# Moving subtractions and rotations ahead of attention from GpSimd to VectorE in an adaLN block on eight cores

## Chip, cores and metric

The kernel runs on one Trainium2 chip as one program on 8 cores. The metric is the device time in microseconds (us) of the slowest core. The engines are named as in the profile: PE is TensorE (PEld its weight loads), DVE is VectorE, ACT is ScalarE, POOL is GpSimd, SP is SyncE, which here only issues transfers.

## What is computed

One transformer block on 2048 tokens of width 1024, modulated by a vector `c`:

```python
mod = (silu(c) @ wmod).reshape(1, 6, 1, -1)            # sa, ca, ga, sb, cb, gb
h = layernorm(x) * (1 + ca) + sa
x = x + ga * attention(h, Wq, Wk, Wv, Wo)              # 32 heads of 32, 8 key/value heads, rotary, causal
h = layernorm(x) * (1 + cb) + sb
x = x + gb * ffn(h, route_w, A, Bw)                    # top-1 of 8 low-rank experts
```

`ga` and `gb` are first pushed away from zero to at least 0.25 in size. All is float32.

## The kernel before

**Split products.** A float32 product is made of three products of a rounded and a remaining part (high by high, high by low, low by high), because the PE reads a rounded float32 (`F32R`). So each operand is split: ACT copies it into the rounded format, the high part, and another engine subtracts that from the original, the low part.

**Work ahead of attention.** Each core computes keys and values for all 2048 tokens, and queries for its own 256. The tokens come as 4 chunks of 512 (`NCH`), each as 4 quarters of the width (`QPI`), so there are 16 token quarters `q`. A quarter, 128 x 1024, is loaded from `x_t` into a ring of 3 (`raw`, `load_raw`), ACT writes the high part into a ring of 6 (`split`, `split_hi`, L578), and POOL the low part (`split_lo` of POOL, L1122, the instruction at L1125), which counts `xlo_done`. PE waits for `xlo_done` in `keys` (L1247), ACT in `copy_own` (L595). In the program of POOL the load of quarter `q + 2` follows the subtraction of quarter `q` and a wait for `xlo_done >= q`. Quarters 16 to 23 are those of `Wq`: they are split by ACT (L589) and DVE (`split_lo` of DVE, L767, L765), and 16 to 18 are loaded by POOL, 19 to 23 by SP.

**Layernorm.** Its mean and its factor 1/std are not applied to the tokens. DVE takes statistics of the natural rows (`row_stats`, L786; one tile of 128 rows each, loaded by SP into a ring of 3, `load_rows`), and `norms` (L792) makes factors of four tiles. PE turns them (`turn_stats`, L1220, in the middle of `keys(n)` for n > 0), ACT and DVE split them (`stat_leading`, `stat_rows`), and PE ends the keys with them (`finish_keys`, L1253, which counts `qk_ready`). The factor goes into the tables of sines and cosines (`scale_trig`, L836).

**Rotation.** A post `p` is half a chunk of keys (0 to 7) or a quarter of the query heads (8 to 11). DVE multiplies it by cosines and sines (`rope_products`, L844; L851, L852), POOL adds and subtracts the products (`rotate`, L1139; two instructions of 128 x 256, L1142 and L1143), ACT makes the high part (`rope_hi`, L622), DVE the low part (`rope_lo`, L854; L857), and SP stores both (`store_split`, L442) to DRAM, from where attention loads its stacks.

**Modulation.** 48 pieces of 512 KB of `wmod` go through a ring of 3 (`load_mod`, SP). DVE takes the product of each with `c` and its sum (`modulate`, L755; L760). The first 8 give the scale that the high and low parts of the weights need (`ca1`, L911), the next 8 the shift, the others gates and the second norm.

**Order.** All orders are written out by hand. For chunk n DVE does: `rope_products(2n)`, rows, `rope_products(2n + 1)`, two tiles of rows, `rope_lo(2n)`, one modulation, rows, `norms(n + 1)`, `rope_lo(2n + 1)`, two modulations, `stat_rows`, two `scale_trig`, three modulations, and then `rope_products(2n + 2)`. POOL does `rotate(2n)`, `rotate(2n + 1)`, and then four quarters; where the profile speaks of the start of chunk n below, it is the first `rope_products` of it. PE does `values(n, 0..3)`, then `keys(n + 1)`, which end the chunk: `qk_ready`. After 4 chunks come the queries, then 8 groups of heads of attention (score maxima, exponentials, values), the output projection and the feed-forward part. POOL adds probabilities there (L1191).

The waits of the two steps that move, as they stand before:

```python
pool.wait_ge(hi_done, q + 1)          # split_lo
...
pool.wait_ge(xlo_done, q)             # then load_raw(q + RAW_RING - 1)
...
pool.wait_ge(by_ready, p + 1)         # rotate
wait_past(pool, rot_lo_ready, p)
```

Of the kernel before, what the change touches and what calls it, by code (L numbers as in the profile page):

```python
# [189 lines left out]
def build_program(nc, io, out):  # L190
# [16 lines left out]
    with ctx:  # L207
# [543 lines left out]
        def _(dve):  # L751
# [20 lines left out]

            def newton(v, s, a0, a1, a2, dst):
# [79 lines left out]

            def rope_lo(p):  # L854
                dve.wait_ge(rot_hi_ready, p + 1)
                wait_past(dve, split_out[p % 2], stored(p // 2))
                nc.vector.tensor_tensor(rot_lo[:, p % 2], rot[:], rot_hi[:, p % 2].bitcast(F32), ALU.subtract).then_inc(rot_lo_ready, 1)  # L857
# [50 lines left out]
            for i in range(KT):  # L908
                modulate(i)
            dve.wait_ge(wm_used, KT)  # L910
# [8 lines left out]
            for t in range(TPC):  # L919
                if t:  # L920
                    row_stats(t - 1)
                modulate(KT + 2 * t)
                modulate(KT + 2 * t + 1)
            dve.wait_ge(zeros_ready, 1)
# [23 lines left out]
            for n in range(NCH):  # L948
                rope_products(2 * n)
                if n + 1 < NCH:  # L950
                    tile = (n + 1) * TPC
                    row_stats(tile)
                    rope_products(2 * n + 1)
                    row_stats(tile + 1)
                    row_stats(tile + 2)
                    rope_lo(2 * n)
# [3 lines left out]
                    rope_lo(2 * n + 1)  # L960
                    more_modulation(2)
                    stat_rows(n + 1)
                    scale_trig(2 * n + 2)
                    scale_trig(2 * n + 3)
                    more_modulation(MOD_PER_CHUNK - 3)
                else:
                    split_lo(XQ)
                    more_modulation(1)
                    rope_products(2 * n + 1)
                    split_lo(XQ + 1)  # L970
                    more_modulation(1)
                    rope_lo(2 * n)
                    more_modulation(1)
                    rope_lo(2 * n + 1)
                    scale_trig(2 * NCH)
# [8 lines left out]
            rope_products(2 * NCH)  # L984
            more_modulation(1)
# [18 lines left out]
            rope_products(2 * NCH + 1)  # L1004
            bias_rows(2)
# [7 lines left out]
            rope_products(2 * NCH + 2)  # L1013
            dve.wait_ge(gate_turned, 1)
# [8 lines left out]
            for t in range(STEPS):  # L1023
# [3 lines left out]
                if t == 1:  # L1027
                    rope_products(POSTS - 1)
                if t == LAST_POST + 1:
# [91 lines left out]
        def _(pool):  # L1121
            def split_lo(q):  # L1122

                pool.wait_ge(hi_done, q + 1)
                nc.gpsimd.tensor_tensor(split[:, q % SPLIT_RING, 1], raw[:, q % RAW_RING], split[:, q % SPLIT_RING, 0].bitcast(F32),  # L1125
                                        ALU.subtract).then_inc(xlo_done, 1)
                if q:

                    pool.wait_ge(xlo_done, q)
                    if q == 1:  # L1130

                        pool.wait_ge(wm_used, KT - 2)
                        load_raw(RAW_RING - 1)
                    load_raw(q + RAW_RING - 1)

            def load_raw(q):
                pool.dma_start(raw[:, q % RAW_RING], raw_source(q)).then_inc(raw_in[q % RAW_RING], 16)

            def rotate(p):  # L1139
                pool.wait_ge(by_ready, p + 1)  # L1140
                wait_past(pool, rot_lo_ready, p)
                nc.gpsimd.tensor_tensor(rot[:, 0], by_cos[:, 0], by_sin[:, 1], ALU.subtract)  # L1142
                nc.gpsimd.tensor_tensor(rot[:, 1], by_sin[:, 0], by_cos[:, 1], ALU.add).then_inc(rot_ready, 1)  # L1143
# [6 lines left out]
            for q in range(QPI + 2):  # L1150
                split_lo(q)
            for n in range(NCH):
                rotate(2 * n)
                rotate(2 * n + 1)
                for q in range((n + 1) * QPI + 2, min(XQ, (n + 2) * QPI + 2)):
                    split_lo(q)
                if n == NCH - 2:
                    pool.wait_ge(xlo_done, XQ)
# [442 lines left out]
```

## Time and profile before

| what | value |
|---|---|
| runs | 466.43, 467.5, 468.54 us; median 467.5 us |
| profiled execution | 469.97 us |
| its span, slowest core (core 0) | 468.1 us |
| spans of the cores | 448.3 to 468.1 us |
| busy in the span of core 0 | PE 376.3, PEld 270.7, DVE 315.5, ACT 160.7, POOL 200.6 us |
| DMA | 75.58 MB, mean 161 GB/s |

The profiled execution is one run of its own and took 2.5 us longer than the median; 1.9 us of its time lie around the span of core 0. The profile gives busy time by engine, by 40 slices of the span and by group of instructions, the idle time ahead of each and what ended it ("<-"), and a chain of work that ended last. A busy share says only how full an engine is, not whether the end waits for it.

### The profile page before, as it was taken

How to read it: one execution, taken by the hardware profiler on the slowest of the kernel's cores; microseconds unless marked ns; L12 is line 12 of the kernel's file. 1: busy time of each engine (PE TensorE's matmuls, PEld its weight loads, DVE VectorE, ACT ScalarE, POOL GpSimd, SP SyncE). 2: the span in 40 equal slices, each digit the busy share in tenths (PEclk: the TensorE clock that was granted, in tenths of full speed). 3: DMA queues.
4: the chain of work that ended last, by engine and by line, in shares of the span. 5: the costliest groups of instructions: out<-in, count | busy, mean ns of one | idle time of the engine just before them, and what ended most of it. 6: DMA issues, size and time to landing. Idle time of an engine off the chain costs nothing.

```text
span 468.1 us, 8323 instructions; the slowest of 8 cores (448.3 to 468.1 us)
## 1 busy us (share of the span) xinstructions
PE 376.3 (80%) x3305; PEld 270.7 (58%) x3305; DVE 315.5 (67%) x625; ACT 160.7 (34%) x273; POOL 200.6 (43%) x141
## 2 busy tenths in 40 slices
PE   3009635699959988979678987999999999899986
PEld 2008602678828854858355845665656656567864
DVE  1749563998879786877557578777787777510384
ACT  2123302042033142052221062645556555543221
POOL 1415410174445350341110074778686876976200
PEclk9999955599968979988865688999999999979998
DMA  7999996788879947875794121814405131010202
GB/s 166 296 255 271 288 275 226 218 284 252 228 267 239 297 129 237 224 230 169 175 317 110 50 86 47 239 42 109 120 30 148 39 111 48 3 47 1 91 1 90
DMA packets 29799, 75.58 MB, mean 161 GB/s; under 512 B 3632, under 2 KB 13120, under 8 KB 28864
## 3 DMA queue, kind: packets, MB, share of 16 engines
q1 hardware_dynamic: 27024, 65.08, 46.6%
q0 software_dynamic: 2736, 9.96, 8.5%
q8 instruction: 26, 0.43, 0.4%
q14 instruction: 13, 0.11, 0.1%
HBM read 67.65 MB, written 7.35 MB: 160 GB/s over the span
## 4 chain that ended last, share of the span: by engine, by line
PE 38%; DVE 12%; DMA 8%; issue 6%; POOL 2%; ACT 1%; SPq 1%; DVEq 0%; ACTq 0%; POOLq 0%
PE psum_banks L1328 11%; PE psum_banks L1369 7%; PE psum_banks L1346 7%; PE psum_banks L1452 5%; DVE products L760 3%; DMA wmod_ring<-in_wmod_t 3%; PE psum_banks L1234 3%; PE psum_banks L1384 2%; DMA q_split<-rotated_lo 2%; DMA x_rows<-in_x_rows 2%; POOL prob_sums L1191 1%; DVE psum_banks L874 1%; PE psum_banks L1350 1%; DVE part_max L877 1%; DVE rotated_lo L857 1%
## 5 line engine op out<-in xcount | busy, mean ns | idle before, releaser
L708 ACT ACTIVATE probs<-psum_banks 128x1024 f32<-128x1024 f32 (+6 forms) x112 | 74.4, 686 | 94.7 <-PE psum_banks L1350 90.3
L760 DVE CUSTOM_DVE_ANT_0 products<-wmod_ring,c_rows 128x1024 f32<-128x1024 f32 x48 | 81.8, 1704 | 35.8 <-DMA wmod_ring<-in_wmod_t 33.5
L1328 PE MATMUL psum_banks<-k_stack,q_by_sub 96*128 96x512 f32 (+1 forms) x160 | 73.0, 484 | 16.0 <-DVE part_max L874 6.9
L877 DVE TENSOR_REDUCE part_max<-psum_banks 128x1 f32<-128x512 f32 x96 | 65.6, 689 | 25.4 <-PE psum_banks L1328 23.8
L1191 POOL TENSOR_TENSOR prob_sums<-prob_sums,probs 128x896 f32<-128x896 f32 (+4 forms) x40 | 74.9, 1873 | 6.0 <-ACT probs L708 0.4
L1234 PE MATMUL psum_banks<-split_ring,w_kv 128*128 128x512 f32 x192 | 51.0, 427 | 26.2 <-DVE w_kv L765 26.2
L1142 POOL TENSOR_TENSOR rotated<-c_wide 128x256 f32<-128x256 f32 x12 | 13.6, 1133 | 126.1 <-DVE c_wide L852 96.5
L1125 POOL TENSOR_TENSOR split_ring<-raw_ring,split_ring 128x1024 fp32r<-128x1024 f32 x16 | 39.9, 2491 | 55.8 <-ACT split_ring L586 55.6
L1234 PEld LDWEIGHTS psum_banks<-split_ring,w_kv 128*128 128x128 f32 x192 | 39.5, 209 | 36.5 <-issue 27.5
L1346 PE MATMUL psum_banks<-q_stack,k_stack 97*128 97x512 f32 (+4 forms) x192 | 57.1, 365 | 1.9 <-ACT probs L708 1.9
L1234 PE MATMUL psum_banks<-w_kv,split_ring 128*128 128x256 f32 x384 | 51.8, 293 | 0.0
L1234 PEld LDWEIGHTS psum_banks<-w_kv,split_ring 128*128 128x128 f32 x384 | 48.9, 199 | 3.4 <-issue 2.2
L1328 PEld LDWEIGHTS psum_banks<-k_stack,q_by_sub 96*128 96x128 f32 x160 | 32.1, 212 | 30.9 <-issue 10.6
L874 DVE CUSTOM_DVE_ANT_0 psum_banks<-psum_banks,masks_bf 128x512 f32<-128x512 f32 (+1 forms) x64 | 35.1, 570 | 20.7 <-PE psum_banks L1328 20.6
L1369 PE MATMUL psum_banks<-probs,v_all 128*32 128x256 f32 (+15 forms) x1024 | 43.1, 294 | 0.0
L1346 PEld LDWEIGHTS psum_banks<-q_stack,k_stack 97*128 97x128 f32 x192 | 36.3, 198 | 10.3 <-issue 4.0
L1234 PE MATMUL psum_banks<-x_own,split_ring 128*128 128x256 f32 x192 | 35.5, 346 | 3.1 <-DVE split_ring L765 3.1
L1234 PEld LDWEIGHTS psum_banks<-x_own,split_ring 128*128 128x128 f32 x192 | 32.9, 250 | 7.4 <-DVE split_ring L765 3.5
L889 DVE RECIPROCAL o_rec<-psum_banks 128x64 f32<-128x64 f32 x32 | 15.8, 525 | 28.6 <-PE psum_banks L1389 28.6
L1369 PEld LDWEIGHTS psum_banks<-probs,v_all 128*32 128x32 f32 x1024 | 23.8, 113 | 13.3 <-ACT probs L708 5.0
L622 ACT ACTIVATE rotated_hi<-rotated 128x512 fp32r<-128x512 f32 x12 | 7.6, 632 | 68.3 <-POOL rotated L1143 68.3
L1350 PE MATMUL psum_banks<-masks_bf 128*128 128x32 bf16 (+1 forms) x192 | 26.9, 193 | 0.0
(143 smaller groups left out, 504.1 us busy)
## 6 DMA issues: line engine op xcount, KB each, us to landing
wmod_ring<-in_wmod_t SPq DMA_DIRECT2D x48, 512.0 KB, 7.4
raw_ring<-in_x_t POOLq DMA_DIRECT2D x16, 512.0 KB, 9.1
x_rows<-in_x_rows SPq DMA_DIRECT2D x16, 512.0 KB, 8.6
k_stack<-k_split SPq DMA_DIRECT2D x8, 512.0 KB, 5.6
wo_raw<-in_wo SPq DMA_DIRECT2D x8, 512.0 KB, 6.1
raw_ring<-in_wq SPq DMA_DIRECT2D x5, 512.0 KB, 4.5
v_all<-in_wkv SPq DMA_DIRECT2D x4, 512.0 KB, 12.6
trig<-in_trig SPq DMA_DIRECT2D x8, 256.0 KB, 9.2
```

The source lines that it names most:

```text
L708: nc.scalar.activation(dst, src, ACT.Exp, scale=SCORE_SCALE).then_inc(prob_ready, 1)
L760: nc.vector.tensor_tensor_reduce(junk[:], wm[:, i % MOD_RING], c_bc[:], 1.0, 0.0, ALU.mult, ALU.add, accum_out=mod[:, m:m + 1]).then_inc(w ...
L874: ins = nc.vector.tensor_tensor_reduce(bank[:, col:col + n], bank[:, col:col + n], mask_qk[:, 2 * SUBKEYS - n:], 1.0, LOWEST, ALU.add, ALU ...
L877: ins = nc.vector.tensor_reduce(cell, bank, op=ALU.max, axis=AX.X)
L1125: nc.gpsimd.tensor_tensor(split[:, q % SPLIT_RING, 1], raw[:, q % RAW_RING], split[:, q % SPLIT_RING, 0].bitcast(F32), ALU.subtract).then_ ...
L1191: nc.gpsimd.tensor_tensor(acc[:, :, kb * OWNB:], first, tile(kb), ALU.add).then_inc(sum_added, 1)
L1234: last = nc.tensor.matmul(dst, lhs(l, kt), rhs(r, kt), start=first and i == 0, stop=False)
L1328: last = nc.tensor.matmul(bank[:, col:col + n], q_sub[g % 2][:, s], ks[v][0:STACK, key:key + n], start=True, stop=True)
L1346: nc.tensor.matmul(dst, ks[v][:, kb * P:(kb + 1) * P], qs[v][:, j:j + per_bank, OWN - w:], start=True, stop=False)
L1350: last = nc.tensor.matmul(dst, ident_b, mask, start=False, stop=True)
L1369: last = nc.tensor.matmul(psum[j * HD:(j + 1) * HD, bank, OWN - w:OWN], v_all[:, kb, g * HD:(g + 1) * HD], probs[:, t % NP, at + j * w:at ...
L1452: last = nc.tensor.matmul(psum[:, PROJ_BANK[t] + half], l[:, g, rows], r[:, g, cols], start=g == 0 and i == 0, stop=g == KVH - 1 and i == 2)
```

## The change

VectorE gets two new steps. `token_lo(q)` is the subtraction of quarter `q` and `rotate(p)` the two rotation instructions, with the same operands, waits and counts that POOL had. They are put at written-out places of the DVE program; some steps of DVE change places with them (`rope_lo(2n)` moves ahead of `rope_products(2n + 1)`, and `rope_lo(2n + 1)` ahead of the modulation). POOL keeps the loads of the quarters, one loop that waits for `xlo_done >= q` and issues the load of quarter `q + 2`, its memsets, and its work in attention.

```diff
+            def token_lo(q):
+                dve.wait_ge(hi_done, q + 1)
+                nc.vector.tensor_tensor(split[:, q % SPLIT_RING, 1], raw[:, q % RAW_RING], split[:, q % SPLIT_RING, 0].bitcast(F32),
+                                        ALU.subtract).then_inc(xlo_done, 1)
...
+            def rotate(p):
+                dve.wait_ge(by_ready, p + 1)
+                wait_past(dve, rot_lo_ready, p)
+                nc.vector.tensor_tensor(rot[:, 0], by_cos[:, 0], by_sin[:, 1], ALU.subtract)
+                nc.vector.tensor_tensor(rot[:, 1], by_sin[:, 0], by_cos[:, 1], ALU.add).then_inc(rot_ready, 1)
...
             for i in range(KT):
                 modulate(i)
+                if i in (1, 3):
+                    token_lo(i // 2)
...
                 if t:
                     row_stats(t - 1)
+                else:
+                    token_lo(2)
                 modulate(KT + 2 * t)
+                if t == 0:
+                    token_lo(3)
                 modulate(KT + 2 * t + 1)
+                if t in (1, 2):
+                    token_lo(3 + t)
...
             for n in range(NCH):
                 rope_products(2 * n)
+                rotate(2 * n)
                 if n + 1 < NCH:
                     tile = (n + 1) * TPC
                     row_stats(tile)
+                    rope_lo(2 * n)
                     rope_products(2 * n + 1)
+                    rotate(2 * n + 1)
                     row_stats(tile + 1)
                     row_stats(tile + 2)
-                    rope_lo(2 * n)
+                    rope_lo(2 * n + 1)
                     more_modulation(1)
                     row_stats(tile + 3)
                     norms(n + 1)
-                    rope_lo(2 * n + 1)
-                    more_modulation(2)
+                    token_lo((n + 1) * QPI + 2)
+                    more_modulation(1)
+                    token_lo((n + 1) * QPI + 3)
+                    more_modulation(1)
                     stat_rows(n + 1)
                     scale_trig(2 * n + 2)
                     scale_trig(2 * n + 3)
+                    for q in range((n + 2) * QPI, min(XQ, (n + 2) * QPI + 2)):
+                        token_lo(q)
                     more_modulation(MOD_PER_CHUNK - 3)
                 else:
                     split_lo(XQ)
+                    rope_lo(2 * n)
+                    rope_products(2 * n + 1)
+                    rotate(2 * n + 1)
                     more_modulation(1)
-                    rope_products(2 * n + 1)
                     split_lo(XQ + 1)
-                    more_modulation(1)
-                    rope_lo(2 * n)
-                    more_modulation(1)
                     rope_lo(2 * n + 1)
+                    more_modulation(2)
                     scale_trig(2 * NCH)
                     more_modulation(1)
...
             rope_products(2 * NCH)
+            rotate(2 * NCH)
...
             rope_products(2 * NCH + 1)
+            rotate(2 * NCH + 1)
...
             rope_products(2 * NCH + 2)
+            rotate(2 * NCH + 2)
...
                     rope_products(POSTS - 1)
+                    rotate(POSTS - 1)
...
         @block.gpsimd
-            for q in range(QPI + 2):
-                split_lo(q)
-            for n in range(NCH):
-                rotate(2 * n)
-                rotate(2 * n + 1)
-                for q in range((n + 1) * QPI + 2, min(XQ, (n + 2) * QPI + 2)):
-                    split_lo(q)
-                if n == NCH - 2:
-                    pool.wait_ge(xlo_done, XQ)
-                    load_raw(XQ + RAW_RING - 1)
+            for q in range(1, XQ + 1):
+                pool.wait_ge(xlo_done, q)
+                if q == 1:
+                    pool.wait_ge(wm_used, KT - 2)
+                    load_raw(RAW_RING - 1)
+                load_raw(q + RAW_RING - 1)
...
+            pool.wait_ge(zeros_ready, 2)
...
-            for p in range(2 * NCH, POSTS):
-                rotate(p)
```

## Rows read from the trace of the kernel before

**Rows 1.** The page: busy time, 40 slices, and the chain that ended last by engine.

```profile
PE 376.3 (80%) x3305; PEld 270.7 (58%) x3305; DVE 315.5 (67%) x625; ACT 160.7 (34%) x273; POOL 200.6 (43%) x141
...
PE 38%; DVE 12%; DMA 8%; issue 6%; POOL 2%; ACT 1%; SPq 1%; DVEq 0%; ACTq 0%; POOLq 0%
```

**Rows 2.** Stretches: length, busy PE PEld DVE ACT POOL, granted clock, DMA share, GB/s.

```profile
31.00:65.00 34.00, 19.54 (x96) 16.73 (x96) 25.38 (x33) 10.72 (x20) 13.22 (x8) 0.89 0.96 284
...
87.00:118.00 31.00, 31.00 (x173) 26.00 (x173) 27.77 (x47) 9.12 (x20) 15.72 (x12) 0.93 0.83 243
118.00:153.00 35.00, 29.32 (x151) 22.75 (x151) 29.08 (x48) 9.01 (x20) 16.12 (x13) 0.85 0.86 249
153.00:187.00 34.00, 29.96 (x145) 20.87 (x144) 25.23 (x48) 9.67 (x22) 10.45 (x9) 0.90 0.72 220
```

**Rows 3.** Timeline of DVE: start, duration, instruction, and idle time before it.

```profile
118.62 0.68 DVE L851 TENSOR_TENSOR c_wide<-psum_banks,trig_scaled 128x512 f32<-128x512 f32 x1
...
131.14 0.69 DVE L789 BATCH_NORM_STATS2 ln_stats<-x_rows 128x6 f32<-128x512 f32 x1 [4.20 <-DMA x_rows<-in_x_rows]
...
148.94 3.24 DVE L760 CUSTOM_DVE_ANT_0 products<-wmod_ring,c_rows 128x1024 f32<-128x1024 f32 x1
...
153.49 0.68 DVE L851 TENSOR_TENSOR c_wide<-psum_banks,trig_scaled 128x512 f32<-128x512 f32 x1
...
184.99 1.23 DVE L760 CUSTOM_DVE_ANT_0 products<-wmod_ring,c_rows 128x1024 f32<-128x1024 f32 x1 [4.11 <-DMA wmod_ring<-in_wmod_t]
```

**Rows 4.** Timeline of PE, chunks 1 and 2: turned statistics, keys, bias parts of `Wq`.

```profile
135.39 0.80 PE L1227 MATMUL psum_banks<-identity,rstd_wide 128*128 128x128 f32 x2 [5.68 <-DVE rstd_wide L813]
...
147.21 0.73 PE L1258 MATMUL psum_banks<-stat_stack,bias_stack 6*128 6x512 f32 x2
...
169.14 0.49 PE L1227 MATMUL psum_banks<-identity,rstd_wide 128*128 128x128 f32 x2 [2.07 <-DVE rstd_wide L813]
...
173.40 7.42 PE L1234 MATMUL psum_banks<-split_ring,w_kv 128*128 128x512 f32 x24
...
182.27 1.05 PE L1205 MATMUL psum_banks<-raw_ring,bias_weights 128*32 128x512 f32 x4 [0.46 <-DMA raw_ring<-in_wq]
184.83 1.05 PE L1205 MATMUL psum_banks<-raw_ring,bias_weights 128*32 128x512 f32 x4 [1.51 <-DMA raw_ring<-in_wq]
```

**Rows 5.** Groups by line, 0 to 235 us: busy, mean ns, idle before.

```profile
L760 DVE CUSTOM_DVE_ANT_0 products<-wmod_ring,c_rows 128x1024 f32<-128x1024 f32 x45 | 76.8, 1707 | 35.8 <-DMA wmod_ring<-in_wmod_t 33.5 <-issue 0.6
...
L1125 POOL TENSOR_TENSOR split_ring<-raw_ring,split_ring 128x1024 fp32r<-128x1024 f32 x16 | 39.9, 2491 | 55.8 <-ACT split_ring L586 55.6
...
L857 DVE TENSOR_TENSOR rotated_lo<-rotated,rotated_hi 128x512 fp32r<-128x512 f32 x10 | 13.4, 1336 | 3.2 <-ACT rotated_hi L622 3.2
...
L1143 POOL TENSOR_TENSOR rotated<-c_wide 128x256 f32<-128x256 f32 x10 | 7.7, 772 | 0.0
...
L906 DVE TENSOR_TENSOR c_wide<-c_col,c_rec 128x1024 f32<-128x1024 f32 x1 | 1.2, 1225 | 0.0
```

**Rows 6.** Timelines of POOL and DVE around 100 us.

```profile
93.57 0.67 DVE L857 TENSOR_TENSOR rotated_lo<-rotated,rotated_hi 128x512 fp32r<-128x512 f32 x1
...
99.41 2.90 DVE L857 TENSOR_TENSOR rotated_lo<-rotated,rotated_hi 128x512 fp32r<-128x512 f32 x1
102.23 3.67 DVE L760 CUSTOM_DVE_ANT_0 products<-wmod_ring,c_rows 128x1024 f32<-128x1024 f32 x1
...
99.36 2.40 POOL L1125 TENSOR_TENSOR split_ring<-raw_ring,split_ring 128x1024 fp32r<-128x1024 f32 x1 [2.71 <-ACT split_ring L586]
...
102.44 2.37 POOL L1125 TENSOR_TENSOR split_ring<-raw_ring,split_ring 128x1024 fp32r<-128x1024 f32 x1
```

**Rows 7.** Loads of token quarters on POOL between 100 and 152 us: issue, landing.

```profile
L1137 POOL DMA_DIRECT2D raw_ring<-in_x_t x8: 722/722/724, 101.7 to 151.0; - x8
...
DMA to landing us min/median/max: 4.7/6.5/9.2
```

**Rows 8.** Timeline of PE: score maxima right after the products of post 10.

```profile
244.88 2.08 PE L1328 MATMUL psum_banks<-k_stack,q_by_sub 96*128 96x512 f32 x3 [1.12 <-DVE part_max L874]
```

More of the change, by code:

```diff
@@ L1121, in _ @@
         def _(pool):
[L1122 to L1134, printed above, removed]
             def load_raw(q):
                 pool.dma_start(raw[:, q % RAW_RING], raw_source(q)).then_inc(raw_in[q % RAW_RING], 16)
[L1139 to L1143, printed above, removed]
             for q in range(RAW_RING - 1):
```

## The prediction

> **What bounds the kernel now.** I read the page first. PE is busy 80% of the span and leads the chain that ended last; POOL has 2% of that chain [rows 1]. So POOL's work counts only through what it holds up. The change touches the time ahead of attention, so I read the stretches next, cut where `rope_products(2n)` starts a chunk: 87, 118.6, 153.5 and 187.5 us. In the first chunk PE is busy all 31 us; the next two last 35 and 34 us with about 5 us of idle PE each, while DVE is busy 25 to 29 us and DMA moves 220 to 249 GB/s, below the 284 GB/s of the stretch 31 to 65 us [rows 2]. No engine is full, so a loop of waits sets the pace.
>
> The timelines of DVE and PE show that loop. After `rope_products(2)` at 118.62, DVE takes statistics of one tile, which lets SP load the last tile of the next chunk; DVE then waits 4.20 us for it, until 131.14 [rows 3]. `norms` follow, and PE, which has waited 5.68 us for them, turns the statistics at 135.39 and ends the keys at 147.2 plus 0.73 [rows 4]. But `rope_products(4)` starts only at 153.49 [rows 3]: DVE has a backlog of 5.5 us behind `qk_ready`. In chunk 2 PE waits 2.07 us for the norms, then 0.46 and 1.51 us for quarters of `Wq`, so that `qk_ready` comes at about 186.5 [rows 4]; DVE has waited 4.11 us for modulation weights until 184.99, two modulations end at 187.5, and the next products start [rows 3].
>
> The backlog of DVE is partly POOL's doing. The groups by line give 45 modulations at 1707 ns each, where one alone takes as long as the 1225 ns of L906, of the same width; ten `rope_lo` have a mean of 1336 ns [rows 5]. The two timelines side by side say why: `rope_lo` takes 0.67 us alone, but 2.90 us from 99.41, when POOL began a subtraction at 99.36 that ended at 101.76; 101.76 + 0.67 = 102.43, near its end at 102.31. The modulation from 102.23 takes 3.67 us across the next subtraction, 102.44 to 104.81 [rows 6]. A VectorE operation that reads two SBUF tensors thus stands still while POOL's runs. Up to 235 us that costs DVE 45 x (1.707 - 1.225) = 21.7 and 10 x (1.336 - 0.67) = 6.7, together 28.4 us.
>
> **Prices of what is added.** A `token_lo` has two SBUF inputs and 1024 elements: L906 gives 1.23 us; `rope_lo` at 512 elements takes 0.67, so twice that, 1.34, is the upper end, and 2.49, POOL's mean, the far one [rows 5, 6]. I take 1.2, since instructions in a row overlap a little. A rotation is two of 256 elements: halves of a 0.67 instruction give 0.67 a pair, and POOL's 0.77 each gives 1.54 as the far end [rows 5, 6]; I take 0.7, nearest in kind. Up to 235 us that is 16 x 1.2 + 10 x 0.7 = 26.2 us added to DVE against 28.4 removed. So DVE's total hardly moves; what counts is where in the loop each lies.
>
> The Trainium skill (VectorE: DVE Perf Modes, the section on the TRN2 errata) has a float32 `tensor_tensor` take (N + 151) cycles at 0.96 GHz; as an estimate from that page a `token_lo` is 1.22 us and a rotation pair 0.85. By it each chunk would be 0.3 us longer, some 1 us in all, than by the halves of the row.
>
> **Step 1, up to the first chunk.** POOL's loads no longer queue behind its own subtractions: the load of quarter q + 2 goes out when quarter q - 1 is subtracted, one quarter earlier than before, and quarter 8 before the first chunk instead of after its rotations. That stretch is full of DMA: share 0.96 at 284 GB/s [rows 2]. One more 512 KB ahead of the modulation weights costs 0.524 MB / 284 GB/s = 1.8 us, if all of it is in the way; below, nothing, if it fits in gaps. `token_lo(0)` to `(5)` lie where DVE waits for those weights anyway, and without them the wait is only longer. Term +1.8 (0 to +1.8).
>
> **Step 2, chunk 0, DVE.** Removed: the stalls of one `rope_lo` (2.2), the modulation of 3.67 (2.4), and two later ones like the 3.24 of the next chunk (about 3.2 together), and a wait of about 0.4 for POOL's rotation. Added: two rotations 1.4, four `token_lo` 4.8, and 0.3 of waiting for ACT's high part, now that `rope_lo` follows at once. 6.5 - 8.2 = -1.7; PE is full there and the norms come about 2 us later after the products, which meets the moment PE wants them. Term -1.7 (0 to -1.7).
>
> **Step 3, chunk 1.** The same sum: stalls of 2.2 + 2.4 + 2.0 (3.24 - 1.22), one more of 1.7 at a small copy, 0.4 of waiting, against 6.5: -2.2. The cover is the load of the last tile: 0.7 of rotation ahead of it goes straight through the 4.20 us wait and comes back in the backlog of 5.5, which is where the gain is taken. Term -2.2 (+0.7 to -3.5).
>
> **Step 4, chunk 2, PE.** Now 2 us early, the norms meet PE about 1.1 us early after the rotation's 0.7 and the ACT wait. The loads of quarters 17 and 18 go out one subtraction earlier, so the waits of 0.46 and 1.51 go: -2.0. PE's keys after the 2.07 us wait take 7.42 us, at the lower clock for most of it (mean 0.90 over the stretch [rows 2, 4]); with a shorter wait I count half of what that could give, 1.5. Together -4.6 at the start of chunk 3 against before, which holds steps 1 to 3, so this step is -2.5 (0 to -5).
>
> **Step 5, behind the chunks.** POOL's rotations were hidden there behind DVE's own modulation and gates. On DVE, rotation 8 delays `rope_lo(8)`, which the stored queries and so attention wait for: +0.7. Rotations 9 to 11 lie among score maxima, where PE waits for DVE now and then, 1.12 us right behind the products of post 10 [rows 8]: +0.7 of a possible 1.4. POOL's own queue holds only loads then; SP's orders stay, and its loads of keys move with PE.
>
> **Sum.** 1.8 - 1.7 - 2.2 - 2.5 + 0.7 + 0.7 = -3.2 us against the profiled execution of 469.97 (span 468.1 and 1.9 around it), which lies 2.5 above the median. Taken off the median: 467.5 - 3.2 = 464.3 us. A measurement can tell about 0.5%, 2.3 us, from no change.
>
> **Rivals.** (A) *VectorE waits for a load in line, slower.* `token_lo(9)` and `token_lo(13)` wait for ACT's high part, that for the load of the quarter, and behind them on DVE stand three modulations and the next `rope_products`; on POOL the same wait held up nothing. The load goes out when `token_lo(6)` or `(10)` ends, some 7.5 us ahead of the place. Landings took 4.7 to 9.2 us with a median of 6.5 [rows 7]. Up to about 7 us it costs nothing; at 10, with ACT's 1 us, 3 us a chunk, in two chunks. Then steps 2 and 3 come to +2 instead of -3.9: 467.5 + 2.7 = about 470 us. For it: DMA gets denser when loads go out early. Against: the median. Chance 0.17.
>
> (B) *DMA takes the gain.* The same bytes must pass in less time: chunk 1 moves 249 GB/s over 35 us, and at 284 it could not be shorter than 30.7 [rows 2]. Loads that stretch as the loop shortens leave half of steps 2 to 4, -3.2, and the rest as it is: 1.8 - 3.2 + 1.4 = 0, 467.5 us. Chance 0.27.
>
> (C) *PE becomes the only bound.* If the norms always arrive ahead of PE, it never idles and keeps its clock; chunks 1 and 2 shrink by PE's idle, 5.7 and 4.0 us, and some clock: -11 with step 2, +3.2 of steps 1 and 5: 467.5 - 8 = 459.5 us. Chance 0.13.
>
> (D) *The stalls do not go*, as attention's POOL work is not touched: no, since POOL does nothing but issue loads (722 to 724 ns each, though DVE was busy [rows 7]). I count this in B.
>
> **Numbers.** My forecast has 0.43: 464.3, itself from 462 to 466. With C, faster by over 0.5% (below 465.2) gets 0.13 + 0.32 + 0.10 from B's lower end = 0.55; within 0.5% 0.27; slower (above 469.8) 0.18. The range goes from C's 459.5 to A's 470.
>
> **What to look for.** Right, if modulations and `rope_lo` before 235 us fall to about 1.23 and 0.68 us; `token_lo` shows 1.2 us and a rotation pair 0.7; the products at the start of the chunks move from 87, 118.6, 153.5, 187.5 to about 89, 119, 151, 183; the waits for `Wq` quarters vanish. Wrong, if DVE idles for ACT's high part at `token_lo(9)` or `(13)` (A), if waits for rows and modulation weights grow (B), or if the first chunk starts more than 2 us late.

## The result and the profile after

| | us |
|---|---|
| before, measured beside the change | 467.62 (466.43 to 468.54) |
| the change | 475.24 (470.29 to 477.07) |
| ratio of after to before | 1.0146, 95% interval [1.0096, 1.0195] |

By the ratio the change is slower by about 6.8 us; 464.3 was forecast, and 475.24 lies above the range, which ended at 470. Now and then the cores of one die show a lower clock and an execution takes some per cent longer; all ratios here leave such executions out. The profiled execution is the fastest of the four of the change: 470.29 us, with spans of 455.7 to 468.5 us. Its slowest core is core 4.

The page of the profile after, busy time and the chain by engine, against [rows 1]:

```profile
PE 379.4 (81%) x3305; PEld 273.4 (58%) x3305; DVE 311.8 (67%) x665; ACT 160.6 (34%) x273; POOL 138.5 (30%) x101
...
PE 41%; DVE 12%; DMA 9%; issue 4%; POOL 1%; ACT 1%; SPq 0%; DVEq 0%; ACTq 0%; POOLq 0%
```

POOL lost 62 us of work, and DVE, with 40 instructions more, is busy 4 us less. The groups by line of core 4 up to 235 us say why, against [rows 5]:

```profile
L760 DVE CUSTOM_DVE_ANT_0 products<-wmod_ring,c_rows 128x1024 f32<-128x1024 f32 x45 | 55.0, 1221 | 35.4 <-DMA wmod_ring<-in_wmod_t 28.3 <-ACT c_rows L642 5.6
...
L776 DVE TENSOR_TENSOR split_ring<-raw_ring,split_ring 128x1024 fp32r<-128x1024 f32 x16 | 19.4, 1219 | 3.9 <-ACT split_ring L586 3.9
...
L869 DVE TENSOR_TENSOR rotated_lo<-rotated,rotated_hi 128x512 fp32r<-128x512 f32 x10 | 6.8, 676 | 0.0
...
L863 DVE TENSOR_TENSOR rotated<-c_wide 128x256 f32<-128x256 f32 x10 | 4.2, 425 | 0.3
L864 DVE TENSOR_TENSOR rotated<-c_wide 128x256 f32<-128x256 f32 x10 | 4.2, 418 | 0.0
```

A modulation went from 1707 to 1221 ns and `rope_lo` from 1336 to 676 ns: ahead of attention the stalls are gone. The chunks of core 0, as stretches (length, busy PE PEld DVE ACT POOL, granted clock, DMA share, GB/s), against [rows 2]:

```profile
87.80:118.00 30.20, 30.20 (x164) 25.31 (x165) 26.43 (x55) 9.03 (x20) 2.89 (x4) 0.90 0.74 236
118.00:148.00 30.00, 27.31 (x136) 20.97 (x136) 26.70 (x58) 9.01 (x20) 2.89 (x4) 0.89 0.95 285
148.00:180.00 32.00, 28.90 (x165) 21.55 (x163) 24.31 (x55) 9.46 (x22) 1.45 (x2) 0.99 0.84 244
```

The chunks start at 87.8, 118.0, 148.0 and 180.0 us (forecast: 89, 119, 151, 183), the last 7.5 us earlier than before. PE's waits on core 0 between 118 and 180 us, against [rows 4]:

```profile
133.72 0.49 PE L1234 MATMUL psum_banks<-identity,rstd_wide 128*128 128x128 f32 x2 [2.69 <-DVE rstd_wide L819]
166.28 0.49 PE L1234 MATMUL psum_banks<-identity,rstd_wide 128*128 128x128 f32 x2 [1.09 <-DVE rstd_wide L819]
177.96 1.05 PE L1212 MATMUL psum_banks<-raw_ring,bias_weights 128*32 128x512 f32 x4 [2.01 <-DMA raw_ring<-in_wq]
```

On core 0 the wait for the norms fell from 5.68 to 2.69 and from 2.07 to 1.09 us; that for a quarter of `Wq` did not vanish (2.01 us, before 0.46 and 1.51). Core 0 is not typical of the first of these waits: its median over the eight cores is 4.5 us before and 4.9 after. That of the second fell from 1.5 to under 0.3 us, and in chunk 2 the waits for `Wq` are gone on three cores and last 0.4 to 2.0 us in all on the others (before, 1.2 to 3.4 on every core). What fell on all cores is the time from the end of PE's keys to the next products on DVE: at the start of chunk 2 from a median of 5.5 to 1.9 us. At the start of chunk 1 it is still 7.0 (before 7.5), and a wait on DVE is part of it, here on core 4:

```profile
112.11 1.22 DVE L776 TENSOR_TENSOR split_ring<-raw_ring,split_ring 128x1024 fp32r<-128x1024 f32 x1 [3.87 <-ACT split_ring L586]
113.25 1.22 DVE L760 CUSTOM_DVE_ANT_0 products<-wmod_ring,c_rows 128x1024 f32<-128x1024 f32 x1
```

This is `token_lo(9)`, with the three modulations behind it; all eight cores have the wait, 2.4 to 3.9 us. Still, a gain is there at 180 us. It is lost behind that. A table over all eight cores shows where; each number is the median of the cores' own lengths, worked out from the starts of the named instructions, and "maxima n" is the instruction that negates the maxima of head group n (`neg_max`, L878).

| stretch | before | after |
|---|---|---|
| up to the first chunk | 83.5 | 84.9 |
| chunk 0 | 31.0 | 30.6 |
| chunk 1 | 33.6 | 31.8 |
| chunk 2 | 33.3 | 29.2 |
| (start of chunk 3) | 183.2 | 177.1 |
| start of chunk 3 to maxima 0 | 67.1 | 68.4 |
| maxima 0 to maxima 1 | 21.2 | 28.2 |
| maxima 1 to maxima 2 | 25.2 | 26.8 |
| maxima 2 to the end | 163.2 | 162.1 |
| span | 458.3 | 462.9 |

The table compares one execution with another, and ahead of attention executions of one kernel differ: chunk 3 starts at 177.1, 178.9 and 181.5 us in the three profiles of the change (here, e10 and e5 below), so the 6.1 us are known only to a few us. The loss is steadier, 54.6, 55.7 and 55.7 us from maxima 0 to maxima 2.

6.1 us are won up to chunk 3, and 8.2 are lost between maxima 0 and maxima 2 (medians of the sum of both stretches, 46.4 and 54.6; the ranges of the cores, 44.9 to 49.3 and 53.9 to 55.8, do not touch). In that stretch lies the last of the twelve rotations. Three timelines of core 4 after the change (start, duration, instruction, idle time before it), first POOL:

```profile
263.03 0.24 POOL L1193 COPY prob_sums<-probs 128x64 f32<-128x64 f32 x1 [63.08 <-ACT probs L708]
263.83 2.23 POOL L1198 TENSOR_TENSOR prob_sums<-probs 128x960 f32<-128x960 f32 x1 [0.56 <-ACT probs L708]
266.20 4.16 POOL L1198 TENSOR_TENSOR prob_sums<-prob_sums,probs 128x896 f32<-128x896 f32 x2
```

DVE:

```profile
264.16 0.68 DVE L858 TENSOR_TENSOR c_wide<-psum_banks,trig_scaled 128x512 f32<-128x512 f32 x1
264.87 1.47 DVE L863 TENSOR_TENSOR rotated<-c_wide 128x256 f32<-128x256 f32 x1
266.26 2.29 DVE L864 TENSOR_TENSOR rotated<-c_wide 128x256 f32<-128x256 f32 x1
268.47 1.27 DVE L889 TENSOR_REDUCE part_max<-psum_banks 128x1 f32<-128x512 f32 x2
```

PE:

```profile
263.52 0.71 PE L1335 MATMUL psum_banks<-k_stack,q_by_sub 96*128 96x512 f32 x2
...
269.21 0.80 PE L1335 MATMUL psum_banks<-k_stack,q_by_sub 96*128 96x256 f32 x2 [4.54 <-DVE part_max L889]
...
270.56 0.77 PE L1335 MATMUL psum_banks<-k_stack,q_by_sub 96*128 96x512 f32 x1
```

POOL's first sum of probabilities began at 263.83 and ended at 266.06. The rotation begun at 264.87 ended at 266.34, 0.28 behind it; the second, begun at 266.26 just behind the next sum (266.20, ending at about 268.28), ended at 268.55. Together they take 3.76 us where two alone take 0.84. Behind them on DVE stand the maxima that free PE's banks, and PE stands 4.54 us (4.53 to 4.55 on all eight cores). The same place before, POOL on core 0:

```profile
271.87 0.72 POOL L1142 TENSOR_TENSOR rotated<-c_wide 128x256 f32<-128x256 f32 x1 [26.41 <-DVE c_wide L852]
272.55 0.73 POOL L1143 TENSOR_TENSOR rotated<-c_wide 128x256 f32<-128x256 f32 x1
273.22 0.24 POOL L1186 COPY prob_sums<-probs 128x64 f32<-128x64 f32 x1
273.60 2.22 POOL L1191 TENSOR_TENSOR prob_sums<-probs 128x960 f32<-128x960 f32 x1
```

and PE:

```profile
272.44 0.72 PE L1328 MATMUL psum_banks<-k_stack,q_by_sub 96*128 96x256 f32 x2 [0.82 <-DVE part_max L877]
...
276.13 0.51 PE L1328 MATMUL psum_banks<-k_stack,q_by_sub 96*128 96x512 f32 x1
```

There POOL's program had the last rotation ahead of its sums, so the sums could not start until it was done, and PE waited 0.82 us. What the longer wait brings with it shows in stretches of 20 us behind it, core 4 after:

```profile
270.00:290.00 20.00, 19.87 (x117) 10.88 (x115) 12.78 (x30) 6.41 (x10) 5.39 (x4) 0.50 0.16 53
290.00:310.00 20.00, 18.96 (x251) 12.44 (x254) 13.03 (x34) 10.12 (x16) 12.05 (x7) 0.85 0.50 142
```

and core 0 before:

```profile
272.00:292.00 20.00, 16.18 (x153) 9.92 (x154) 16.24 (x35) 7.59 (x12) 13.87 (x9) 0.86 0.17 54
292.00:312.00 20.00, 18.96 (x276) 12.14 (x276) 15.03 (x35) 12.27 (x18) 15.10 (x10) 0.97 0.50 142
```

The granted clock is 0.50, the lower of the two levels (1.2 GHz), for the whole 20 us, and PE is busy 19.87 of them: a score product takes 0.77 instead of 0.51 us. So it is on four of the eight cores; on the other four these 20 us have 0.76 and the next 20 0.78 or 0.79. Before, no core is below 0.66 in the first 20 us, seven are at 0.83 to 0.91, and all are at 0.91 to 1.00 in the next.

### The profile page after: what moved, and what is told of

Its sections match the earlier page's. It is cut to its first block, busy times and chain, and to the rows that moved or that the text cites. A ratio compares the mean times of both kernels' runs of the same rounds, so it can differ in the third digit from the quotient of the medians.

```text
span 468.5 us, 8325 instructions; the slowest of 8 cores (455.7 to 468.5 us)
## 1 busy us (share of the span) xinstructions
PE 379.4 (81%) x3305; PEld 273.4 (58%) x3305; DVE 311.8 (67%) x665; ACT 160.6 (34%) x273; POOL 138.5 (30%) x101
## 4 chain that ended last, share of the span: by engine, by line
PE 41%; DVE 12%; DMA 9%; issue 4%; POOL 1%; ACT 1%; SPq 0%; DVEq 0%; ACTq 0%; POOLq 0%
PE psum_banks L1335 12%; PE psum_banks L1376 8%; PE psum_banks L1353 7%; PE psum_banks L1459 5%; DMA wmod_ring<-in_wmod_t 5%; PE psum_banks L1241 2%; PE psum_banks L1391 2%; DVE products L760 2%; DMA x_rows<-in_x_rows 2%; DMA q_split<-rotated_lo 1%; POOL prob_sums L1198 1%; PE psum_banks L1357 1%; DVE part_max L889 1%; DVE psum_banks L886 1%; DVE split_ring L765 1%
## 5 line engine op out<-in xcount | busy, mean ns | idle before, releaser
L1335 PE MATMUL psum_banks<-k_stack,q_by_sub 96*128 96x512 f32 (+1 forms) x160 | 76.4, 507 | 14.0 <-DVE part_max L886 5.5
L760 DVE CUSTOM_DVE_ANT_0 products<-wmod_ring,c_rows 128x1024 f32<-128x1024 f32 x48 | 58.6, 1221 | 35.4 <-DMA wmod_ring<-in_wmod_t 28.3
L1353 PE MATMUL psum_banks<-q_stack,k_stack 97*128 97x512 f32 (+4 forms) x192 | 58.9, 375 | 1.8 <-ACT probs L708 1.8
L1241 PE MATMUL psum_banks<-w_kv,split_ring 128*128 128x256 f32 x384 | 52.1, 295 | 0.0
L1154 POOL DMA_DIRECT2D raw_ring<-in_x_t x16 | 11.7, 731 | 134.6 <-DVE split_ring L776 111.5
L1335 PEld LDWEIGHTS psum_banks<-k_stack,q_by_sub 96*128 96x128 f32 x160 | 33.5, 221 | 29.4 <-DVE part_max L889 13.2
L1376 PE MATMUL psum_banks<-probs,v_all 128*32 128x256 f32 (+15 forms) x1024 | 45.1, 303 | 0.0
L1353 PEld LDWEIGHTS psum_banks<-q_stack,k_stack 97*128 97x128 f32 x192 | 37.9, 206 | 10.9 <-issue 5.1
L1193 POOL COPY prob_sums<-probs 128x64 f32<-128x64 f32 x8 | 1.9, 236 | 86.4 <-ACT probs L708 63.1
```

The lines of the kernel that those rows point to most:

```text
L760: nc.vector.tensor_tensor_reduce(junk[:], wm[:, i % MOD_RING], c_bc[:], 1.0, 0.0, ALU.mult, ALU.add, accum_out=mod[:, m:m + 1]).then_inc(w ...
L1241: last = nc.tensor.matmul(dst, lhs(l, kt), rhs(r, kt), start=first and i == 0, stop=False)
L1335: last = nc.tensor.matmul(bank[:, col:col + n], q_sub[g % 2][:, s], ks[v][0:STACK, key:key + n], start=True, stop=True)
L1353: nc.tensor.matmul(dst, ks[v][:, kb * P:(kb + 1) * P], qs[v][:, j:j + per_bank, OWN - w:], start=True, stop=False)
L1376: last = nc.tensor.matmul(psum[j * HD:(j + 1) * HD, bank, OWN - w:OWN], v_all[:, kb, g * HD:(g + 1) * HD], probs[:, t % NP, at + j * w:at ...
```

## The experiments

The theory was: the last rotation on DVE is held by POOL's sums, and PE's wait with the lower clock behind it is the loss. Rivals: any rotation among the maxima costs (8 to 10 too); attention's new place in time costs it; the lower clock comes from what PE did ahead of attention. "Ratio" is always against the kernel before on the same chip, with its 95% interval.

### Where the loss is

**e1_last_on_pool**: the change, with the last rotation on POOL ahead of its sums.

```diff
 rope_products(POSTS - 1)
-rotate(POSTS - 1)
...
+for p in range(POSTS - 1, POSTS):   # POOL, ahead of its sums
+    rotate(p)
```

> The changed kernel with one rotation, the last (post 11, inside attention), back on GpSimd ahead of its sums. Theory (lock): that rotation reads two SBUF tensors on VectorE while GpSimd's first sums of probabilities run, stands still behind them (3.8 us instead of 0.7), PE waits 4.5 us and then runs the first group at the lower clock. Then here the wait of PE at that point falls from 4.5 to about 1 us, the time from the first negated maxima to the second falls from 27 to 29 us to about 21 to 23, and the kernel takes about 460 us, 7 to 9 below the kernel before. Rival (clock history): PE, busier ahead of attention, is granted the lower clock in the first group whatever happens there; then that stretch stays at 27 us or more and the time at 470 to 475 us. Rival (place): nothing of the loss is in this rotation; same outcome as clock history, with the wait of PE elsewhere.

Measured: 0.9879 [0.9828, 0.993]. **e2_late_on_pool** has the same with `range(2 * NCH, POSTS)`, rotations 8 to 11 on POOL.

> The changed kernel with the four query rotations (posts 8 to 11) back on GpSimd; the key rotations and the token subtractions stay on VectorE. Lock theory: as with the last one alone, about 460 us; the other three bring between -0.7 (rotation 8 off the path of the stored queries) and +1 us (GpSimd is slower by 0.8 us and its handoff costs two waits). If rotations 8 to 10 were part of the loss, this one would be over 2 us faster than the one with only the last moved. Clock history: 470 to 475 us.

Measured: 0.988 [0.9838, 0.9922]. **e3_before_last_on_dve**: the kernel before, with only the last rotation on DVE.

> The kernel before with only the last rotation moved to VectorE, as in the change. Lock theory: the sums of GpSimd start ahead of it and hold it up, so this alone costs PE about 4 us of waiting and some lower clock: 4 to 9 us slower than the kernel before, 472 to 476 us. Clock history or place: within 1.5 us of before (0.7 us of added VectorE time).

Measured: 1.0031 [0.9968, 1.0094], with single times from 463 to 489 us. The ratio rests on three of the twelve: the time shows no loss, against the expectation. **e4_sums_wait**: the change, with the last rotation on DVE and POOL's sums made to wait for it.

```diff
 pool.wait_ge(stack_ones, BUFS)
+pool.wait_ge(rot_ready, POSTS)
```

> The changed kernel with all rotations on VectorE, but GpSimd waits for the last one before its first sum, so that nothing of GpSimd runs beside it. Lock theory: the last rotation takes 0.7 to 0.8 us in all, and the kernel takes 459 to 462 us, as with the rotation on GpSimd. If it is the place of the rotation in VectorE's order rather than the lock, this stays within 2 us of the changed kernel (475).

Measured: 0.9965 [0.9923, 1.0006], less than was expected: 0.9% above e1 on the same chip.

The timelines say more than the times. DVE of core 0 in e3:

```profile
258.54 1.46 DVE L857 TENSOR_TENSOR rotated<-c_wide 128x256 f32<-128x256 f32 x1
259.93 2.29 DVE L858 TENSOR_TENSOR rotated<-c_wide 128x256 f32<-128x256 f32 x1
```

DVE of core 0 in e4:

```profile
254.00 0.42 DVE L863 TENSOR_TENSOR rotated<-c_wide 128x256 f32<-128x256 f32 x1
254.34 0.42 DVE L864 TENSOR_TENSOR rotated<-c_wide 128x256 f32<-128x256 f32 x1
254.68 1.28 DVE L889 TENSOR_REDUCE part_max<-psum_banks 128x1 f32<-128x512 f32 x2
```

POOL of core 0 in e4:

```profile
254.89 0.24 POOL L1194 COPY prob_sums<-probs 128x64 f32<-128x64 f32 x1 [63.63 <-DVE rotated L864]
```

and PE of core 0 in e4:

```profile
255.41 0.51 PE L1336 MATMUL psum_banks<-k_stack,q_by_sub 96*128 96x256 f32 x2 [1.61 <-DVE part_max L889]
```

One moved rotation, in the old kernel, makes the whole stall (e3: 1.46 + 2.29 us; from maxima 0 to maxima 2 the cores 4 to 7 take 54.4 to 56.1 us). The same instruction in the same place on DVE with POOL held back takes 0.42 + 0.42 us, PE waits 1.61 instead of 4.54, and the kernel is no longer slower than before (e4). In e1 PE waits 0.83 us, as before:

```profile
260.20 0.50 PE L1342 MATMUL psum_banks<-k_stack,q_by_sub 96*128 96x256 f32 x2 [0.83 <-DVE part_max L889]
```

So the stall comes from the sums beside the rotation; the order on DVE, rotations 8 to 10, and an earlier attention do not make it: e1 and e2 come out equal, and all of e1, e2 and e4 have the earlier attention. What keeps e4 0.9% above e1 is open. From maxima 0 to maxima 2 both take 46.8 us in the median, but two cores of e4 take 51.1 and 51.2.

### What the stall costs

**e5_change_again** is the change itself on another chip, and **e8_stall_alone** is e1 with a stall of DVE that needs no POOL:

```diff
 rope_products(POSTS - 1)
+for _ in range(3):
+    link(nc.vector.tensor_reduce(cell[:], c_bc[:], op=ALU.max, axis=AX.X))
+    wait()
```

> The changed kernel itself once more, on the chip and in the rounds of the next three. Lock theory: 1.5% slower than before, about 7 us, and 12 us slower than the kernel with only the last rotation on GpSimd; the last rotation on VectorE takes 1.5 + 2.3 us, and from the first negated maxima to the third pass 54 to 56 us, where the kernel before and the one with the last rotation on GpSimd took 45 to 49. Rival: the 475 us were an accident of few runs, and it comes out within 0.5% of before.

Measured: 1.0198 [1.0144, 1.0251].

> The kernel with the last rotation on GpSimd, plus three reductions of 1024 elements on VectorE right behind the last rope products, 3.7 us with one SBUF input and no lock, extra work that the reference does not need. It has the stall of PE without its cause. If a stall there costs its length and then the lower clock of the first group, it is 6 to 9 us slower than the kernel with the last rotation on GpSimd (461), with 52 to 56 us from the first to the third negated maxima. If the stall costs only its length, 3 to 4 us. If the lock does harm beyond the stall (to GpSimd's sums), this is clearly faster than the changed kernel.

Measured: 1.0156 [1.0098, 1.0214]. On its slowest core, 5, DVE has the stall

```profile
263.79 3.72 DVE L1060 TENSOR_REDUCE hold_cell<-c_rows 128x1 f32<-128x1024 f32 x3
```

and PE, in its timeline, the wait:

```profile
268.29 0.79 PE L1345 MATMUL psum_banks<-k_stack,q_by_sub 96*128 96x256 f32 x2 [4.58 <-DVE part_max L889]
```

with the clock behind it, as a stretch of e8 on core 5:

```profile
267.00:287.00 20.00, 18.58 (x111) 10.33 (x111) 12.91 (x30) 5.50 (x8) 10.17 (x6) 0.51 0.17 53
```

3.72 us of other work in the place of the rotation give the picture of the change: the same wait, 0.51 behind it (0.50 on four cores, 0.72 to 0.78 on the other four), and a time within the interval of e5, on the same chip. From maxima 0 to maxima 1 e8 takes 28.7 us against e1's 21.4: 7.3 us for a wait 3.8 longer.

**e10_change_beside**, **e11_last_on_pool_beside** and **e12_short_stall** ran beside each other on a third chip: the change, e1, and e8 with `range(1)`.

> The changed kernel itself, on the same chip and in the same rounds as the next one, for their direct difference: 1.4 to 2.0% slower than before.

Measured: 1.0137 [1.0085, 1.0189].

> The kernel with the last rotation on GpSimd again, beside the changed kernel: 1.0 to 1.4% faster than before, 12 to 15 us faster than the changed kernel. In the profiles, 8 to 9 us of that lie between the first and the third negated maxima; where the rest lies is open, and the stages on all cores of the two should show it.

Measured: 0.9986 [0.9938, 1.0034], not the expected 1.0 to 1.4% below before.

> As the stall alone, with one reduction of 1.24 us in place of three (extra work). PE's wait grows from 0.8 to about 2 us. If the price is the length of the stall, it is 1.2 us slower than the kernel with the last rotation on GpSimd; if a stall of 2 us already brings the lower clock over the first group, 4 us or more, with over 50 us from the first to the third negated maxima.

Measured: 1.0055 [1.0016, 1.0095]. The change stands 1.0137 / 0.9986 = 1.5% above its repair, about 7 us, from one rotation (the two intervals leave roughly 4 to 10 us). The short stall (1.21 us on DVE) stands 0.7% above e11, some 3.2 us, but the two intervals overlap. PE of core 0 in e12:

```profile
261.66 0.51 PE L1345 MATMUL psum_banks<-k_stack,q_by_sub 96*128 96x256 f32 x2 [2.09 <-DVE part_max L889]
```

and the stretches of e12 behind it, first on core 0 and then on core 1:

```profile
262.00:282.00 20.00, 16.29 (x158) 9.92 (x156) 16.38 (x35) 7.90 (x13) 12.41 (x7) 0.89 0.21 60
282.00:302.00 20.00, 18.96 (x228) 12.10 (x228) 12.41 (x31) 9.13 (x13) 13.22 (x8) 0.77 0.46 136
...
271.00:291.00 20.00, 19.87 (x137) 11.43 (x139) 13.81 (x34) 6.54 (x10) 11.05 (x6) 0.53 0.17 53
291.00:311.00 20.00, 18.96 (x255) 12.31 (x248) 12.99 (x32) 10.40 (x15) 12.88 (x8) 0.87 0.52 142
```

Over all eight cores the five kernels compare so; the clock is the granted one, in the 20 us behind the wait and the 20 us behind those.

| run | PE waits, us | clock, first 20 us | clock, next 20 us | maxima 0 to 2, us: median, range |
|---|---|---|---|---|
| e1 | 0.8 | 0.83 to 0.85 | 0.90 to 1.00 | 46.8, 46.0 to 48.5 |
| e4 | 1.6 | 0.89 to 0.91 | 1.00 on six cores, 0.76 and 0.77 on two | 46.8, 46.7 to 51.2 |
| e12 | 2.0 to 2.1 | 0.53 to 0.69 on six, 0.89 and 0.90 on two | 0.69 to 0.87 | 52.1, 51.9 to 55.0 |
| the change | 4.5 | 0.50 on four, 0.76 on four | 0.78 to 0.93 | 54.6, 54.0 to 55.8 |
| e8 | 4.5 to 4.6 | 0.50 on four, 0.72 to 0.78 on four | 0.68 to 1.00 | 53.9, 49.9 to 58.5 |

The price does not follow the length of the wait. A wait 0.8 us longer than e1's costs six of eight cores nothing in this stretch and two of them over 4 us, those two on which the clock fell; one 1.3 us longer costs 5.3 us in the median; one 3.7 us longer costs 7.8. What decides on which cores the clock falls was not settled.

### Where the gain is

**e6_tokens_only**: the kernel before, with token subtractions on DVE in the change's places and loads that go out as in the change; all rotations stay on POOL. **e7_rotations_only**: rotations 0 to 10 on DVE, the last on POOL, subtractions and loads on POOL as before.

> Only the token subtractions on VectorE, with their early loads; all rotations stay on GpSimd, in the order of before. If the gain ahead of attention comes from ending the stalls of VectorE behind the 2.4 us subtractions, nearly all of the 1.2% is here: 0.985 to 0.992 of before. If it comes from the shorter handoffs of the rotations, this is within 0.5% of before.

Measured: 0.9889 [0.9825, 0.9953].

> Rotations 0 to 10 on VectorE in the order of the change, the last one on GpSimd; the token subtractions and their loads stay on GpSimd. First account: within 0.5% of before, since the stalls remain (modulations of a mean of 1.6 to 1.7 us before 235 us), each rotation may itself meet a subtraction, and GpSimd's rotation latency was hidden. Second account (handoffs): 0.985 to 0.992 of before.

Measured: 1.0052 [1.0003, 1.0102]. Two groups of e7, core 0, up to 235 us:

```profile
L760 DVE CUSTOM_DVE_ANT_0 products<-wmod_ring,c_rows 128x1024 f32<-128x1024 f32 x45 | 79.5, 1766 | 37.8 <-DMA wmod_ring<-in_wmod_t 30.1 <-ACT c_rows L642 5.5 <-issue 0.4
...
L1137 POOL TENSOR_TENSOR split_ring<-raw_ring,split_ring 128x1024 fp32r<-128x1024 f32 x16 | 40.4, 2527 | 109.9 <-ACT split_ring L586 109.8
```

With the subtractions on POOL a modulation still takes 1766 ns, and chunk 1 has a median of 35.6 us (before 33.6). The rotations bring nothing on DVE; the tokens bring all of the gain. With the subtractions on DVE the rotations bring nothing either: e13 and e15 below, without and with rotations 0 to 10 on DVE, come out at 0.9853 and 0.9856 on one chip.

**e9_loads_late**: e1 with each load of a quarter one subtraction later.

```diff
-pool.wait_ge(xlo_done, q)
+pool.wait_ge(xlo_done, min(q + 1, XQ))
```

> The kernel with the last rotation on GpSimd, but with each load of a token quarter one subtraction later, as in the kernel before. If the early loads are part of the gain, this is 1 to 3 us slower than its twin with early loads, in the chunks (VectorE waits for the high part of a quarter); if early loads only crowd the modulation weights (my step 1, +1.8 us up to the first chunk), the first chunk starts 1 to 2 us earlier and the time is the same or 1 us lower.

Measured: 1.0107 [1.0042, 1.0172], against 0.9986 of e11, the same kernel but for this: more than was expected, and slower than the kernel before. From the first chunk to the start of chunk 3 e9 takes 98.6 us on its cores 4 to 7 (median; 100.1 on all eight), against 92.5 in e10, 93.6 in e11 and 95.7 in e12, whose loads are early. A group of e9, core 0, up to 235 us:

```profile
L776 DVE TENSOR_TENSOR split_ring<-raw_ring,split_ring 128x1024 fp32r<-128x1024 f32 x16 | 19.5, 1221 | 8.6 <-ACT split_ring L586 8.6
```

In the median of the cores DVE waits 9.5 us for the high parts in e9 and 4.9 in e11: with late loads the mechanism of rival A is at work, a wait for a load that stands in line on DVE. So a subtraction on DVE needs the early load, and its lateness costs 3 to 6 us in the chunks. How much the early loads would bring with the subtractions left on POOL, no run shows. The other half of the expectation, an earlier first chunk, is not clear: it starts at 83.0 in e9 and at 84.6, 83.6 and 84.3 in e10 to e12, but at 82.8 in e1, also with early loads.

### Does a version beat the kernel before

> Token subtractions and early loads on DVE, all rotations on POOL in the order of before, timed a second time. If the part of the change that pays is the tokens' and it pays on every chip: 0.985 to 0.994 of before, as in its first timing (0.9889), and a wait of PE of 0.8 us at the last rotation. If the gain is one that only some chips show, as 0.9879 and then 0.9986 for e1 would allow: 0.996 to 1.002.

Measured, e6's kernel again: 0.9853 [0.9789, 0.9917]; PE waits 0.81 to 0.83 us at the last rotation on all cores, as expected.

> The change with rotations 8 to 11 on POOL, a second time. If all that the change does up to the fourth chunk pays: 0.985 to 0.994, as in its first timing (0.988). If only some chips show a gain: 0.996 to 1.002, and together with the kernel beside it, so that the two do not differ by more than 0.5%.

Measured, e2's kernel again: 0.9962 [0.9913, 1.0011].

> The change with the last rotation alone on POOL, a third time (0.9879 and 0.9986 before). If 8 to 10 on DVE cost something that the first two timings hid, it is above the kernel with all four on POOL by 0.5% or more; if not, the two are equal within 0.5%. Third value between 0.988 and 0.999 if the spread between chips is all there is.

Measured, e1's kernel a third time: 0.9856 [0.9787, 0.9926]. The tokens alone are faster than before both times (0.9889, 0.9853). The change without its last rotation is so twice of three (0.9879, 0.9986, 0.9856); with all four on POOL, once of two (0.988, 0.9962). e11 and e15 are one kernel on one chip and 1.3% apart, so neither a chip nor rotations 8 to 10 explain the spread, and it stays open; the ratio of e15 rests on two of its six runs. The version to keep is the tokens alone, or all but the last rotation: 1.1 to 1.5% below before in four of these five timings.

## Why the prediction was wrong

- **Prices.** A modulation at 1221 ns (forecast 1.23), `rope_lo` at 676 (0.68), `token_lo` at 1219 (1.2): as put. A rotation pair lasts 425 + 418 = 843 ns, not 0.7; in a row the two start 0.34 apart (e4: 254.00, 254.34, and the next at 254.68), so DVE gives 0.68 to a pair. The 0.85 that was worked out from the Trainium skill (VectorE: DVE Perf Modes) is the duration; the 0.7 from half a row is the spacing. The price was not the fault.
- **Step 1** (+1.8): +1.4 in the median of these two profiles. The term is not settled: over all profiles the first chunk starts at 82.8 to 86.5 us with early loads and at 83.0 to 84.7 with late ones.
- **Steps 2 to 4** (-1.7, -2.2, -2.5): -0.4, -1.8, -4.1 in the medians, -1.3, -4.9, -2.0 on core 0. The start of chunk 3, forecast 4.6 us earlier, came 6.1 earlier (7.5 on core 0). The signs were right, and that ended stalls and early loads carry the chunks as a whole is shown by e6, e7 and e9. The single sizes were not: step 2 gave 1.3 us less than its term, in the chunk where DVE waits 2.4 to 3.9 us ahead of `token_lo(9)`, and step 4 gave 1.6 more. That their sum came near is in part luck. Within step 4 the wait for `Wq` went on three of eight cores, and what a load one quarter earlier is worth in chunks 0 and 1 was not counted at all, only its cost in step 1.
- **Step 5 failed**, in its last term: "Rotations 9 to 11 lie among score maxima, where PE waits for DVE now and then [...]: +0.7 of a possible 1.4." The last of them took 3.76 us, PE waited 4.54 instead of 0.82, and with the clock behind it the stretch from maxima 0 to maxima 2 grew by 8.2 us. The prediction had the mechanism in hand, from `rope_lo` at 99.41 beside POOL's subtraction [rows 6], and counted the stalls that go away. It never asked what POOL runs at the new place of each added instruction. The sentence "POOL's own queue holds only loads then" is untrue for the last rotation: the sums (L1191, two SBUF inputs, about 2.2 us each) start as soon as probabilities exist. What had kept them back was the rotation itself, ahead of them in POOL's program. Taking it away released its own opponent.
- **Rivals.** A came in part. Its sign was that DVE idles for ACT's high part at `token_lo(9)` or `(13)`, and at `token_lo(9)` it does so on every core (2.4 to 3.9 us; at `(13)` at most 0.6). The chunks still got shorter, and A's 470 us came from its wait in two chunks, so it is not what made the loss: e1 and e6 have the same wait (1.6 to 4.2 us) and are faster than before. B did not come: on core 0 chunk 1 moved 285 GB/s and was 30.0 us long, as short as B's arithmetic allowed, and the gain was taken. C did not: PE still waits for the norms, 2.69 and 1.09 us on core 0. D named attention's POOL work and set it aside with "no"; it was the one that decided, not because old stalls stay but because a new one comes.
- **The clock.** Nothing of the sum priced what a wait of PE in attention does to the clock behind it. By e8 that is about half of the loss between two maxima: 3.5 of 7.3 us are beyond the length of the wait.
- **Left over.** The medians of the stretches add up to -6.1 + 1.3 + 8.2 - 1.1 = +2.3 us, the median span grew by 4.6, and the measured difference is 6.8. The profiled execution is the fastest of its four, and of the others only the spans are known, so the remainder was not located. That one rotation carries about 7 us is measured without it (e10 against e11): in the profiles of these two the median spans differ by 7.7 us (464.0 and 456.3) and the stretches from maxima 0 to maxima 2 by 8.1 (55.7 and 47.6). The +1.3 from the start of chunk 3 to maxima 0 fits step 5's +0.7 for rotation 8 in sign and rough size: that stretch takes 67.0 to 69.9 us in the eleven profiles with rotations 8 to 10 on DVE and 64.7 to 67.1 in the six with them on POOL, though e1 and e2 are equal in time.

## What to carry to other kernels

When an instruction with two SBUF inputs moves to VectorE, look up what GpSimd runs at each of its new places, and ask too what on GpSimd was held back by the instruction that left. Price a stall of TensorE by the granted clock of the stretch behind it, not by its length, and read it on every core: in one run of the change four cores had 0.50 and four 0.76. A step that waits for a load stands in line on its new engine, so send its load earlier when it moves. Where a batch of moves mixes a large gain and a small convenience, time them apart: here the tokens brought 1% and one rotation of twelve took 1.5%.

## What the hardware showed

- A VectorE `tensor_tensor` with both inputs in SBUF waits for the end of a GpSimd sum in progress: 1.47 and 2.29 us instead of 0.42 each, ending 0.28 and 0.27 us behind it. The Trainium skill (SBUF — State Buffer, "Who interferes with whom") says that a VectorE instruction with two SBUF inputs contends with a GpSimd instruction that reads SBUF, that the port pair they share is "an exclusive lock", and that the order of issue decides who blocks. The trace agrees, for `rope_lo` too: `rope_lo` 11 took 0.68 us where POOL was idle (after, 274.52) and 1.34 beside a sum (before, 277.28).
- The reductions and masked maxima, which read PSUM, keep their 0.69 and 0.70 us beside the same sums (after, core 4, 271.37 and 276.42).
- A wait of 4.5 us in an otherwise busy PE was followed by 20 us at the lower clock level on four of eight cores (0.50) and by a mean of 0.76 on the other four, though all eight waited 4.53 to 4.55 us. A wait of 2.0 to 2.1 us brought 0.53 to 0.69 on six cores, one of 0.8 us 0.83 to 0.85 on all (the table of e1 to e8).
